# GpSimd's signs of the ternary weights, cut into thirteen pieces and dealt out between the rows' reciprocal roots of the latent attention

### Which function is being tuned?

```python
# x: (4, 256, 256); the layernorm is over the last axis
def _L1_xattn_ref(hidden_q, kv_c, ...):          # the latent attention
    ...
    scores = jnp.einsum('bhsr,bhlr->bhsl', q_r, k_r)
    attn = jax.nn.softmax(scores, axis=-1)
    ctx_c = jnp.einsum('bhsl,bld->bhsd', attn, kv_rope)
    ...

def _quantize(w):                                # the ternary weights
    gamma = jnp.mean(jnp.abs(w))
    return jnp.clip(jnp.round(w / (gamma + EPS)), -1.0, 1.0)

def _L1_ffn_ref(x, w1, w2, w3):                  # w1, w2: (704, 256), w3: (256, 704)
    x1 = x @ _quantize(w1).T
    x2 = x @ _quantize(w2).T
    return (jax.nn.sigmoid(x1) * x2) @ _quantize(w3).T

x = x + jnp.tanh(g_xattn[0]) * _L0_xattn_ref(ctx_512, _layernorm(x), ...)      # graph
x = x + jnp.tanh(g_ffn[0])   * _L0_ffn_ref(_layernorm(x), ...)                 # mixture of experts
x = x + jnp.tanh(g_xattn[1]) * _L1_xattn_ref(_layernorm(x), ctx_512, ...)      # latent
x = x + jnp.tanh(g_ffn[1])   * _L1_ffn_ref(_layernorm(x), ...)                 # ternary
...                                                                            # late: four more steps
```

### What was edited?

The signs are made in thirteen pieces: four of 352 columns for w1, four for w2, four of 320 for w3 and its last 64 rows with 256 columns as before. Each piece is compared, compared and subtracted like a block before, with the same waits. The zeros and the four pieces of w1 now stand behind the first of the latent stage's four `rstd`, the four of w2 behind the second, those of w3 and the context's split behind the third. The context's split goes through two halves of 512 columns, with a count of 2 for SP to wait for. `parts_of(0)` stays where it is, behind the fourth `rstd`. TensorE's first ternary matmul waits for 39 sign instructions where it waited for 12. No other engine's work is changed.

```diff
+SIGN_PIECES = 4 + 4 + 5
...
-            sp.wait_ge(context_parts, 1)
+            sp.wait_ge(context_parts, 2)
...
-            for b in range(NB):
-                rstd(next_no("latent", b))
-
+            signed = [0]
+
+            def signs_of(wf, out_, c, first, count):
+
+                parts = wf.shape[0]
+                piece = slice(first, first + count)
+                pool.tensor_scalar(less[0:parts, piece], wf[:, piece], thr[0:parts, 1, c:c + 1], None, ALU.is_lt) \
+                    .then_inc(ternary_ready, 1)
+                pool.tensor_scalar(wf[:, piece], wf[:, piece], thr[0:parts, 0, c:c + 1], None, ALU.is_gt) \
+                    .then_inc(ternary_ready, 1)
+                pool.wait_ge(ternary_ready, 3 * signed[0] + 2)
+                pool.tensor_tensor(out_[:, piece], wf[:, piece], less[0:parts, piece], ALU.subtract) \
+                    .then_inc(ternary_ready, 1)
+                signed[0] += 1
+                pool.wait_ge(ternary_ready, 3 * signed[0])
+
+            def up_signs(k):
+
+                wf = w12[:, 2 * k:2 * k + 2, :].rearrange("p a b -> p (a b)")
+                signs = w12b[:, 2 * k:2 * k + 2, :].rearrange("p a b -> p (a b)")
+                for first in range(0, 2 * H1, H1 // 2):
+                    signs_of(wf, signs, k, first, H1 // 2)
+
+            def down_signs():
+
+                wf = w3[:, 0:5, :].rearrange("p a b -> p (a b)")
+                for first in range(0, 5 * D, 5 * D // 4):
+                    signs_of(wf, wf, 2, first, 5 * D // 4)
+                last = w3[0:H1 - 5 * P, 5, :]
+                signs_of(last, last, 2, 0, D)
+
+            def context_split_up():
+
+                pool.wait_ge(context_loaded, 16 * 2)
+                for k in range(2):
+                    cols = slice(k * NB * S // 2, (k + 1) * NB * S // 2)
+                    x, apart = ctxT[0:DC, cols], mlp_tmp[0:DC, cols]
+                    high, mid, low = [KPG[:, part, cols] for part in range(3)]
+                    pool.tensor_copy(high, x).then_inc(context_split, 1)
+                    pool.wait_ge(context_split, 3 * k + 1)
+                    pool.tensor_tensor(apart, x, high, ALU.subtract).then_inc(context_split, 1)
+                    pool.wait_ge(context_split, 3 * k + 2)
+                    pool.tensor_copy(mid, apart).then_inc(context_split, 1)
+                    pool.wait_ge(context_split, 3 * k + 3)
+                    pool.tensor_tensor(low, apart, mid, ALU.subtract).then_inc(context_parts, 1)
+                    pool.wait_ge(context_parts, k + 1)
+
+            rstd(next_no("latent", 0))
             pool.wait_ge(filled[6], fill("moe", 6, NB - 1, 0))
             for v in VC:
                 pool.memset(v, 0.0).then_inc(pads_set, 1)
-
             pool.wait_ge(thr_ready, 1)
-            for k, (w, c) in enumerate(((w12[:, 0:2, :], 0), (w12[:, 2:4, :], 1), (w3[:, 0:5, :], 2),
-                                        (w3[0:H1 - 5 * P, 5, :], 2))):
...
+            up_signs(0)
+            rstd(next_no("latent", 1))
+            up_signs(1)
+            rstd(next_no("latent", 2))
+            down_signs()
+            context_split_up()
+            rstd(next_no("latent", 3))
...
-            pool.wait_ge(context_loaded, 16 * 2)
-            x, apart = ctxT[0:DC, :], mlp_tmp[0:DC, 0:NB * S]
...
-                    pe.wait_ge(ternary_ready, 12)
+                    pe.wait_ge(ternary_ready, 3 * SIGN_PIECES)
```

### What did one profiled run look like?

The page is one execution under the profiler, slowest core; times in us unless marked ns, Lnnn a source line. Parts: engine busy times, 40 slices in busy tenths (PEclk is TensorE's granted clock), DMA queues, the critical chain, the costliest instruction groups (busy, mean ns, idle before and its releaser), DMA issues.

```text
span 794.5 us, 13200 instructions
## 1 busy us (share of the span) xinstructions
PE 744.3 (94%) x4754; PEld 590.5 (74%) x4754; DVE 503.2 (63%) x1171; ACT 353.5 (44%) x1178; POOL 190.7 (24%) x230
## 2 busy tenths in 40 slices
PE   6999999999999999989999798999988999999986
PEld 3678888888888888867767565687766777777763
DVE  5758355975895554455656856333578887776863
ACT  2221112111111101376666465422498887877861
POOL 0000013000000000000000996034444455645110
PEclk9999999999999999999999899999999999999999
DMA  8855200000003000300000003000222263676200
GB/s 234 306 187 177 66 1 1 1 0 1 1 1 110 0 1 1 123 27 1 2 1 1 1 1 64 11 1 11 67 80 66 73 80 103 112 111 117 80 16 26
DMA packets 53408, 44.95 MB, mean 57 GB/s; under 512 B 6640, under 2 KB 48608, under 8 KB 53216
## 3 DMA queue, kind: packets, MB, share of 16 engines
q1 hardware_dynamic: 53344, 44.11, 21.7%
HBM read 37.94 MB, written 6.16 MB: 56 GB/s over the span
## 4 chain that ended last, share of the span: by engine, by line
PE 73%; DVE 9%; ACT 8%; issue 4%; DMA 2%; POOL 2%; SPq 2%; ACTq 0%; POOLq 0%; DVEq 0%
PE PS L1674 22%; PE PS L1700 11%; PE PS L1763 4%; PE PS L1928 3%; ACT arena L928 3%; PE PS L1839 3%; PE PS L1779 3%; PE PS L1822 2%; PE PS L1795 2%; ACT arena L998 2%; PE PS L1807 2%; PE PS L1954 2%; PE PS L1854 2%; PE PS L1905 2%; PE PS L2017 2%
## 5 line engine op out<-in xcount | busy, mean ns | idle before, releaser
L808 ACT ACTIVATE arena<-PS 128x256 f32<-128x256 f32 (+3 forms) x192 | 102.4, 563 | 72.4 <-PE PS L1763 37.7
L622 POOL TENSOR_TENSOR RS<-MV,eps 128x2 f32<-128x2 f32 x32 | 6.2, 195 | 526.4 <-DVE MV L1109 449.7
L998 ACT ACTIVATE arena<-PS,W_d 128x256 f32<-128x256 f32 (+1 forms) x256 | 111.2, 459 | 9.5 <-DVE W_d L1390 7.3
L868 ACT ACTIVATE tanh_g<-PS 128x512 f32<-128x512 f32 x48 | 28.7, 597 | 169.6 <-PE PS L1674 169.6
L1674 PE MATMUL PS<-XT,W_g 128*128 128x256 f32 (+1 forms) x400 | 97.2, 385 | 0.0
L1674 PE MATMUL PS<-XT,W_u 128*128 128x256 f32 (+1 forms) x400 | 94.8, 379 | 0.0
L1700 PE MATMUL PS<-W_d,mlp_tmp 128*128 128x256 f32 (+1 forms) x400 | 93.9, 380 | 0.0
L1674 PEld LDWEIGHTS PS<-XT,W_u 128*128 128x128 f32 (+1 forms) x400 | 75.3, 189 | 11.0
L1700 PEld LDWEIGHTS PS<-W_d,mlp_tmp 128*128 128x128 f32 (+1 forms) x400 | 75.6, 190 | 10.3
L1674 PEld LDWEIGHTS PS<-XT,W_g 128*128 128x128 f32 (+1 forms) x400 | 75.0, 192 | 10.6 <-issue 0.8
L928 ACT ACTIVATE arena<-PS,arena 128x256 f32<-128x256 f32 x128 | 58.7, 476 | 15.0 <-DVE arena L1336 12.9
(11 more groups left out here) (230 smaller groups left out, 1347.7 us busy)
## 6 DMA issues: line engine op xcount, KB each, us to landing
NW<-scratch SPq DMA_DIRECT2D x64, 64.0 KB, 2.4
PM<-scratch SPq DMA_DIRECT2D x64, 64.0 KB, 2.4
W_d<-in_w_d SPq DMA_DIRECT2D x1, 3072.0 KB, 10.5
scratch<-W_d SPq DMA_DIRECT2D x14, 192.0 KB, 3.1
arena<-in_wq SPq DMA_DIRECT2D x4, 512.0 KB, 7.3
arena<-in_wo1T SPq DMA_DIRECT2D x4, 512.0 KB, 10.1
W_g<-in_w_g SPq DMA_DIRECT2D x2, 1024.0 KB, 13.4
W_u<-in_w_u SPq DMA_DIRECT2D x2, 1024.0 KB, 15.2
```

The source lines that it names most:

```text
L808: last = act.activation(dst, src, ACT.Copy)
L998: last = act.activation(PL[:, n % 2, k * S:k * S + w], PS[:, bank + x, i * S:i * S + w], ACT.Exp, bias=NML[:, n % 2, k:k + 1], accum_out=D ...
```

### What were the times without the change?

| | |
|---|---|
| time, median of 3 runs | 797.12 us (796.29 to 800.61) |
| profiled execution: span from its first to its last instruction | 794.5 us |
| median less that span | 2.6 us |
| busy: TensorE / VectorE / ScalarE / GpSimd | 744.3 / 503.2 / 353.5 / 190.7 us |
| granted TensorE clock, mean | 0.991 |
| moe stage ends, ternary stage starts, late stage starts | 329, 507, about 563 us |

### What happened to the run time?

The kernel now needs 1.1% less time.

The changed kernel takes 788.5 us, the median of 4 runs from 786.27 to 790.92, beside 797.02 for the kernel before (4 runs). The ratio over the runs is 0.9885, 95% interval 0.9853 to 0.9917 (the two medians alone give 0.9893). It is faster by 1.2%, and 0.5 us from the forecast of 788.0. The profiled run took 787.33 us with a span of 785.5.

A forecast was written before the change was run, and what follows sets the result against it. TensorE, busy 94% of the span, bounds the kernel; GpSimd's signs only disturb VectorE. 11.0 us gained less 1.9 for the pieces takes the span from 794.5 to 785.4; 2.6 more gives 788.0 us, range 785.0 to 792.8.

The forecast's parts named there:

- What the disturbance is: Latent stage: certain VectorE instructions and a GpSimd instruction can't run at once; the second waits, up to some 3.6 us each.
- The gain, 11.0 us: Latent stage's last twelve items: 70.78 us under GpSimd's signs against 59.74 undisturbed, so 11.0 us lost; bounds 10.2 to 11.3.
- the item behind the last batch's output: Last latent batch: the three items after the one with the output added were taken at VectorE's own pace, 4.61 us each.
- The price of the pieces, 1.9 us: Latent stage: about 12 products meeting GpSimd's pieces cost 1.9 us, bounds 0 to 5.7.
- the first product of w2: Behind the second `rstd`: this product's hit is nearly whole, 1.1 us late, 0.3 above what is hidden.
- What is hidden, 0.87 us: Of a product late by 2.50 us at 459.92, TensorE lost 1.63, so 0.87 us is hidden each time.
- The sum: Whole span: 11.0 - 1.9 = 9.1 us less, from 794.5 to 785.4 us.
- The 2.6 us that I added to the span: Whole kernel: the median of 797.12 us lay 2.6 above the span of 794.5, so the forecast time is 788.0.
- Margins of GpSimd: Latent stage: w1, w2 and w3 with context finish 8, 21 and 9 us before the next `rstd`, so none is late.
- Stalls that spread: Latent stage: stalls spread over 12 products without shortening, gain only 5.3 us, 791.8 us; chance 0.14.
- The gain given back: Ternary or late stage waits for something that doesn't move, 797 us; chance 0.09.
- The clock: TensorE, 357 to 438 us: many short idle times halve its clock, 1.9 us each, 801.3 us at seven hits; chance 0.05.

The follow-up runs named there:

- the blocks dealt out: The changed kernel with signs in the old four long blocks, spread over the new places: 800.65 us, 1.0044 of the kernel before.
- the addition early: The changed kernel with VectorE adding a batch's output before that turn's product, not behind it: 786.53 us, run again 788.09 us.
- no signs: The changed kernel without comparisons and subtractions, w1 and w2 signs filled with 1, w3 used as loaded: 788.12 us, 0.9892 of the kernel before.
- The two runs made to exceed it: The changed kernel with sign pieces of 704 and 640 columns, 786.33 us; and with the context split in one part of 1,024 columns, 785.74 us.
- the kernel with 704 columns: The changed kernel with sign pieces of 704 and 640 columns instead of 352 and 320: 786.33 us, 0.9873 of the kernel before.

### Why was the prediction right, point by point?

- **What the disturbance is.** Right. Old lengths in the new place bring the stalls along with them (4.20 and 6.03 us), new lengths in the old place shorten them, and VectorE's row maxima, which read PSUM, keep their 1.21 to 1.23 us before, after, and with the blocks dealt out. So engines hold each other up here without a semaphore between them.
- **The gain, 11.0 us.** Measured 9.75. By item: 432.32 to 473.01 takes 40.69 (40.56 forecast), then 5.36 (5.35), then 5.84 (4.61), then two in 9.14 (9.22). The step that was mis-sized is the one that let the item behind the last batch's output run at VectorE's pace. I had named the wait for that output and given it no price: TensorE idles 2.06 us for L1357, runs at 0.57 behind it, and the item is 1.23 us late. With the addition early these items are 4.57 to 4.65 us apart, which shows the cause.
- **The price of the pieces, 1.9 us.** Measured 0.04 in the stretch, -0.08 against no signs. Two sizes failed. I had about twelve products wait for GpSimd; four do, and otherwise GpSimd comes second. And a comparison keeps a product out for a shorter time than its own length (below), so the first product of w2, priced at 1.1 us, was 0.33 late. None of the four delays passes what is hidden.
- **What is hidden, 0.87 us.** The two runs made to exceed it give 0.64 and 0.55. My row came from a stretch with other disturbances in it, and one item gave it.
- **The sum.** 9.75 - 0.04 = 9.71 in the stretch against 9.1: two errors, -1.3 and +1.9, leave 0.6, and the rest of the span takes 0.7 back (0.31 and 0.40). The 2.6 us that I added to the span are 1.8 us that lie around every run (787.33 against 785.5) and 0.8 by which the profiled run of before was faster than the median. The hit on 788.0 is partly luck.
- **Margins of GpSimd.** w1 was to end at 347 and ended at 346.35; w2 374.5, ended 372.15; the context 427, ended 424.96. No `rstd` was late, and the context's earlier store cost nothing to be seen.
- **The rivals.** Stalls that spread: none. The gain given back: the ternary and late parts take 0.40 us more, as the scatter of the late stage would. The clock: 1.00 from 357 to 438. No idle time of TensorE there was over 0.69 us; the 2.06 us at 473 were followed by a low clock, the 1.40 at 493 and 1.17 at 444 were not.

### What carries over to other kernels?

Where two engines shut each other out by whole instructions, the length of the less urgent one's instructions is the price of a meeting: cut them until the delay is below what the urgent engine's consumer hides (here 0.55 to 0.64 us), and put them where that consumer, and not the urgent engine, sets the pace. Neither half does it alone: pieces left in the old place gave 5.8 of 9.7 us, and blocks moved to the new place lost 2.7. When a gain is counted from undisturbed items, look for the waits that the disturbance had hidden, and measure a short gain over the stretch it falls in, since a run's scatter elsewhere can be larger.

### What was not expected of the hardware?

**A comparison lets a product in before its recorded end.** Undisturbed, a product takes 1.22 us, so one recorded as 356.14 with 4.20 us really began at 359.12. The comparison that it waited for, in the kernel with the blocks dealt out, on GpSimd:

```profile
356.07 3.85 POOL L657 TENSOR_SCALAR mlp_tmp<-mlp_w,thr 128x1408 f32<-128x1408 f32 x1
```

It ends at 359.92, 0.80 us later. In the changed kernel the product at 356.26 began at 356.59 by the same working and the comparison of 352 columns ended at 357.37, 0.78 later. So 352 columns kept it out for 0.40 us of 1.18, and 1,408 for 3.05 of 3.85. The 0.8 us are not the same everywhere, as the kernel with 704 columns shows on GpSimd and VectorE:

```profile
354.20 2.06 POOL L657 TENSOR_SCALAR mlp_tmp<-mlp_w,thr 128x704 f32<-128x704 f32 x1
354.27 1.85 DVE L1374 TENSOR_TENSOR arena<-arena 128x1024 f32<-128x1024 f32 x1
```

Here the product began at 354.90, 1.36 us before the comparison's end at 356.26, and was kept out for 0.70 of 2.06. A subtraction does so much less: the one from 366.93 to 367.86 let the product of 367.36 begin at 367.73, 0.13 before its end. Whether the records of the comparisons end late or their reads end early can't be told from this, nor what sets the lead.

The Trainium skill ("SBUF — State Buffer", section "Who interferes with whom") says that a VectorE instruction with two SBUF inputs contends with a GpSimd instruction that reads SBUF, and that the first to issue shuts the other out for its whole instruction. The trace agrees on who is shut out: the products are, and the row maxima, with one input and that in PSUM, keep their 1.22 us in the same stretches. On the whole instruction it differs by the 0.78 to 1.36 us above for a comparison, and by 0.13 for a subtraction.
